# A two-layer graph network on one core: five of ten gate products made in layer 0 instead of four, three banks for the pre-activation, and other chains between the layers and at the end

## The chip, the cores and the metric

One core of a Trainium2 chip runs the kernel. The metric is the device time of an execution in microseconds (us). Five engines work side by side, each in the order of its own instructions: TensorE (PE; its weight loads are PEld), VectorE (DVE), ScalarE (ACT), GpSimd (POOL), and SyncE (SP), which here only starts transfers. They wait for each other through semaphores.

## The reference

2500 nodes with 256 features, 80,000 edges sorted by destination, 64 features and one of 8 types per edge. All in float32.

```python
# layer 0
W = einsum('rb,bio->rio', comp, basis)          # 8 relations from 4 bases
msg = einsum('ni,rio->nro', x, W)[src, etypes]
x1 = layernorm(x + segment_sum(msg, dst) + x @ loop_weight + bias)
# layer 1
ei = concat([x1[src], edge_attr])               # 256 + 64
core = maximum(ei @ W1 + b1, 0) @ W2 + b2
gate = sigmoid(ei @ Wg + bg)
out = segment_sum(gate * core, dst) + x1
out = layernorm(out) * gamma + beta
return layernorm(x1 + out)
```

## The kernel before

Edges are worked on in tiles of 128; five tiles are a group, 125 groups in all. A group's destinations span fewer than 32 nodes, so a group is summed by products with a one-hot matrix of 32 columns and added at the group's base into a transposed sum.

**Layer 0.** GpSimd gathers the source rows of a group, five indirect transfers into a ring of five groups (`gather_x`, L463), and waits for a slot's release (`x_used`), which VectorE gives with the addition of that group (`add`, L1087). VectorE builds a group's one-hot weights (`weigh`: `hot`, then `whot`, L1076). TensorE multiplies (`step`, L780, 20 records a group), and VectorE adds the result to `sumT0`. The basis makes sums for four bases, which TensorE mixes for each node tile of 125 nodes: `mix_x` (L726 to L731: bias, x, loop weight), `mix_sums` (L738) from `stage`, a copy that ScalarE makes of `sumT0`. VectorE takes the statistics and normalizes (`variance0`, `norm0`), TensorE turns x1 (`turn_x1`, L748), ScalarE copies it to `x1T`, TensorE multiplies it with W1 and Wg (`table`, L756), VectorE adds the biases (L1202), and ScalarE's queue stores the rows as `node_table` (L546). So the node part of layer 1's first product and gate is made once a node. The code is written out by hand: `periods` walks steps u of 25 groups, and `node0_at(u, i, lag)` says which node tile's work stands in a step. Node tile 19, the last, follows the last group.

**Spilled gates.** For chunks (two tiles) 2, 4, 7 and 9 of every ten, the edge part of the gate is made in layer 0: SP loads the edge features (`load_spilled`), VectorE splits them into a rounded part and a remainder (`spill`, L1157 and L1159), TensorE multiplies (`spilled_gates`, L769 and L770), VectorE copies the result out (L1154), SP stores it (`store_gates`, L387). One chunk a group, 124 in all; layer 1 loads them again (`load_gates`, L423).

**Layer 1.** Four groups are a quad: 20 tiles, ten chunks, ten ticks; 31 full quads, then one group. GpSimd gathers rows of `node_table` (L478). In a tick k, TensorE works in the order of these three lines (`tick`, from L929):

```python
turn_rows(u)            # L905: four transposes add the gathered part to bank u % 2
edge_products(u + 1)    # L887: edge part; L893, L894: gate half, if it isn't spilled
second_product(u - 1)   # L919 to L921: twelve products with W2
```

ScalarE makes `h_hi`, the rounded relu (L644), the sigmoid (L653) and a seed of b2 in the bank of the second product (L658). VectorE adds the gate parts (L1308), multiplies the message (L1293) and makes the remainder `h_lo` (L1315). Before chunk u+1 may use its bank, `h_lo` of chunk u-1 must have read it:

```python
if not (static(u) and u < 2):
    pe.wait_ge(lo_ready, u - 1)
    pe.wait_ge(pre_ready, u - 1)
```

Once a quad come the sums by destination (`sums`, L859), their copy (`keep`, L636), two transposes (`turn`, L869) and four additions to `sumT1` (L1284), for which VectorE first loads four bases (`bases_of`, L1256). From quad 12 on a quad also finishes one node tile (a beat): `stage_sums` (L601), `turn_sums` (L848), statistics of the sums and of the residual of the tile before (L1220, L1223), the root (`deviation`, L610, which needs another function table than the sigmoid), and `norms` (L619, L624), `scale_by_gamma`, `add_residual`. The last two node tiles follow behind the last group.

## Time and profile before

| | |
|---|---|
| median of 3 runs | 1790.33 us (1788.42 to 1793.42) |
| the profiled execution, its own time | 1794.09 us |
| its span | 1792.3 us |
| busy: TensorE, VectorE, ScalarE, GpSimd | 1526.0, 1317.5, 758.8, 1233.5 us |
| granted TensorE clock, mean | 0.932 |

The span is from the first instruction to the last of the profiled execution. The page shares it into 40 slices of 44.8 us and gives the busy tenths of each. A busy time is no proof of a bound: the chain of waits (each step followed back to what released it) and the timeline say which engine the others stood for. In the trace a buffer's number is left out of its name: `z0_s` is shown as `z_s`, `e0_r` as `e_r`, `x1_s` as `x_s`.

### The profile page before, as it was taken

The numbers are of one execution on the slowest core, as the hardware profiler recorded it, in microseconds if no ns is written. First come the engines' busy times: TensorE is split into PE (matmuls) and PEld (weight loads), VectorE is DVE, ScalarE is ACT, GpSimd is POOL, SyncE is SP. The second block draws the span as 40 slices with busy tenths as digits, with TensorE's granted clock in tenths as the row PEclk, the third lists the DMA queues.
The fourth block names the chain that finished last, engine by engine and source line by source line (L and its number), as shares of the span: only waits on it lengthen the run. The fifth ranks groups of instructions, "written<-read, shape, count | busy, mean of one in ns | idle before, by whom it ended". The sixth has DMA issues, their size and how long they took to land.

```text
span 1792.3 us, 39797 instructions
## 1 busy us (share of the span) xinstructions
PE 1526.0 (85%) x12004; PEld 1405.5 (78%) x12004; DVE 1317.5 (74%) x2875; ACT 758.8 (42%) x1307; POOL 1233.5 (69%) x1257
## 2 busy tenths in 40 slices
PE   4677677768758776777999999999999999999996
PEld 3666566667757766665999999999999999999995
DVE  7567566666666656654788878888888888888886
ACT  3000000000000000001666766667878787878785
POOL 7777777777777777772776666666666666666661
PEclk9788889888888889888999999999999999999998
DMA  6555555555555555554888888787888877777782
GB/s 187 150 167 168 162 167 171 164 161 169 171 155 172 167 158 162 164 161 141 253 263 243 246 249 242 244 248 236 243 244 242 243 242 237 235 237 239 238 241 57
DMA packets 191168, 360.08 MB, mean 201 GB/s; under 512 B 70209, under 2 KB 88590, under 8 KB 191090
## 3 DMA queue, kind: packets, MB, share of 16 engines
q0 software_dynamic: 80000, 245.84, 46.7%
q1 hardware_dynamic: 94664, 97.52, 17.5%
q10 hardware_dynamic: 16426, 15.82, 3.0%
q8 instruction: 32, 0.52, 0.1%
q14 instruction: 46, 0.38, 0.1%
HBM read 316.30 MB, written 42.75 MB: 200 GB/s over the span
## 4 chain that ended last, share of the span: by engine, by line
PE 35%; POOL 29%; issue 17%; DVE 10%; ACT 4%; DVEq 3%; DMA 2%; POOLq 0%; SPq 0%; ACTq 0%
POOL x_rows L463 28%; PE bank L919 5%; PE bank L921 5%; PE bank L920 5%; PE bank L887 5%; PE bank L905 5%; PE bank L859 3%; DVE msg L1293 2%; DVE h_lo L1315 2%; DVEq L1256 2%; PE bank L893 2%; PE bank L894 2%; DVE edge_r L1215 1%; ACT L653 1%; PE bank L780 1%
## 5 line engine op out<-in xcount | busy, mean ns | idle before, releaser
L478 POOL DMA_INDIRECT rows<-node_table,src_slot x625 | 609.4, 975 | 329.1 <-issue 160.1
L463 POOL DMA_INDIRECT x_rows<-in_x,src_slot x625 | 621.2, 994 | 193.3 <-issue 188.9
L780 PE MATMUL bank<-whot,x_rows 128*128 128x128 f32 x2500 | 384.4, 321 | 211.8 <-DMA x_rows<-in_x,src_slot 177.5
L780 PEld LDWEIGHTS bank<-whot,x_rows 128*128 128x128 f32 x2500 | 362.9, 232 | 230.1 <-issue 145.8
L919 PE MATMUL bank<-w_hi,h_hi 128*128 128x256 f32 x1250 | 348.9, 279 | 6.8 <-ACT bank L658 6.8
L921 PE MATMUL bank<-w_hi,h_lo 128*128 128x256 f32 x1250 | 347.2, 278 | 0.0
L920 PE MATMUL bank<-w_lo,h_hi 128*128 128x256 f32 x1250 | 346.8, 277 | 0.0
L644 ACT ACTIVATE h_hi<-bank 128x512 fp32r<-128x512 f32 x313 | 186.2, 595 | 158.8 <-PE bank L905 157.1
L919 PEld LDWEIGHTS bank<-w_hi,h_hi 128*128 128x128 f32 x1250 | 234.6, 188 | 10.0 <-issue 9.9
L1293 DVE TENSOR_TENSOR msg<-rows,bank 128x512 f32<-128x512 f32 x313 | 212.4, 679 | 39.7 <-PE bank L859 35.7
L1315 DVE SCALAR_TENSOR_TENSOR h_lo<-bank,h_hi 128x512 fp32r<-128x512 f32 x313 | 214.6, 686 | 36.6 <-ACT h_hi L644 34.1
L921 PEld LDWEIGHTS bank<-w_hi,h_lo 128*128 128x128 f32 x1250 | 234.7, 188 | 0.0
L920 PEld LDWEIGHTS bank<-w_lo,h_hi 128*128 128x128 f32 x1250 | 234.6, 188 | 0.0
L653 ACT ACTIVATE rows<-rows 128x512 f32<-128x512 f32 x313 | 196.4, 628 | 66.0 <-DVE rows L1308 65.7
L887 PE MATMUL bank<-edge_r,we_hi 128*128 128x256 f32 x626 | 191.1, 326 | 11.4 <-DVE h_lo L1315 6.9
L905 PE MATMUL bank<-ident,rows 128*128 128x128 f32 x1250 | 190.5, 274 | 6.0 <-DMA rows<-node_table,src_slot 6.0
L658 ACT ACTIVATE bank<-b_bc 128x512 f32<-128x512 f32 x313 | 186.7, 597 | 0.0
L1154 DVE COPY z_s<-bank 128x512 f32<-128x512 f32 x124 | 85.3, 688 | 106.1 <-PE bank L770 101.6
L887 PE MATMUL bank<-edge_r,we_lo 128*128 128x256 f32 x626 | 161.9, 282 | 0.0
L905 PEld LDWEIGHTS bank<-ident,rows 128*128 128x128 f32 x1250 | 142.3, 140 | 20.1 <-issue 12.8
L1087 DVE TENSOR_TENSOR sumT<-sumT,bank 128x256 f32 x125 | 52.7, 422 | 138.6 <-PE bank L780 112.3
L1308 DVE TENSOR_TENSOR rows<-bank,rows 128x512 f32<-128x512 f32 x189 | 129.9, 687 | 13.4 <-DMA rows<-node_table,src_slot 7.9
(107 smaller groups left out, 2253.6 us busy)
## 6 DMA issues: line engine op xcount, KB each, us to landing
edge_gates<-z_s SPq DMA_DIRECT2D x124, 256.0 KB, 2.6
z_s<-edge_gates SPq DMA_DIRECT2D x124, 256.0 KB
edge_f<-in_edge_T SPq DMA_DIRECT2D x125, 160.0 KB
x_rows<-in_x,src_slot POOLq DMA_INDIRECT x625
rows<-node_table,src_slot POOLq DMA_INDIRECT x625, 4.3
e_f<-in_edge_spilled_T SPq DMA_DIRECT2D x124, 64.0 KB
node_table<-table_s ACTq DMA_DIRECT2D x20, 250.0 KB
src_slot<-in_src SPq DMA_DIRECT2D x250, 2.5 KB, 4.0
```

The lines of the kernel that those rows point to most:

```text
L463: pool.indirect_dma_start(out=x_rows[:, q * GROUP + j, :], out_offset=None, in_=x, in_offset=bass.IndirectOffsetOnAxis(ap=src_slot[:, q, j ...
L478: pool.indirect_dma_start(out=rows[:, at, :], out_offset=None, in_=h_table, in_offset=bass.IndirectOffsetOnAxis(ap=src_slot[:, four, j:j + ...
L653: act.activation(gates, gates, ACT.Sigmoid).then_inc(gate_ready, 1)
L658: act.activation(by_edge(4, u, ten), b2_bc[:, :].rearrange("p (o d) -> p o d", o=1).to_broadcast([P, width_of(u), D]), ACT.Copy).then_inc( ...
L780: last = pe.matmul(bank[5 + slot][:, c * NB * WIN:(c + 1) * NB * WIN], x_rows[:, q * GROUP + j, c * P:(c + 1) * P], whot[:, slot, j, :, :] ...
L887: last = pe.matmul(bank[ten % 2][:, c * 2 * P:(c * 2 + width) * P], part[:, c * P:(c + 1) * P], edges, start=(c == 0 and part is we_hi), s ...
L905: last = pe.matmul(bank[ten % 2][:, to:to + P], rows[:, at + j, c * P:(c + 1) * P], ident[:, :], is_transpose=True, start=False, stop=(j = ...
L919: pe.matmul(to, hi, w2_hi[:, c, :], start=False, stop=False, skip_group_check=True)
L920: pe.matmul(to, hi, w2_lo[:, c, :], start=False, stop=False, skip_group_check=True)
L921: last = pe.matmul(to, lo, w2_hi[:, c, :], start=False, stop=(c == C - 1), skip_group_check=True)
L1293: dve.tensor_tensor(msg[:, msg_slots(u, ten), :], rows[:, row_slots(u, ten)[1], D:2 * D], by_edge(4, u, ten), ALU.mult).then_inc(msg_ready, 1)
L1315: dve.scalar_tensor_tensor(out=h_lo[:, half, :, 0:wide], in0=pre_turned(u, ten), scalar=0.0, in1=h_hi[:, half, :, 0:wide].bitcast(F32), op ...
```

## The change

**Spilled gates.** Chunks 1, 3, 5, 7 and 9 of ten are spilled, in the first 30 quads: 150 chunks, six in a round of five groups, as pairs in three of the five, in double buffers (`e0_f`, `e0_r`, `z0_s`, banks 3 and 4). Quad 30 spills none.

**Banks.** In layer 1 the pre-activation goes round three banks, and the gate halves that are left have one, bank 3; from quad 30 on it is two and two. A wait is made for the last use of the bank (`last_use`).

**Layer 0's order.** On TensorE a tile's `turn_x1`, `table` and the next tile's `mix_x` stand ahead of a group's products; a group's products start when four of its five gathers are there (`x_last`). On VectorE `norm0` and `table` come at the head of a step. The last tile's `mix_sums` reads `sumT0` itself, and eight products without use follow it (`keep_warm`). The table's rows are stored as 112 and 13.

**Layer 1's ends.** ScalarE runs one sigmoid without use ahead of layer 1. The remainder of a group's edges is made by one instruction. The first normalization becomes two instructions of VectorE (`centre`, and a scaled `add_residual`), none of ScalarE. At the end the last group's messages have slots of their own, its sums are made transposed (`sums_turned`) and added by `add_last`, and the last tile's transposes read `sumT1` itself. The sums of quad 30 stand behind the last second product, the last roots behind the last sigmoid.

```diff
-SPILLED = (2, 4, 7, 9)
+SPILLED = (1, 3, 5, 7, 9)
+SPILL_UNITS = ((0, 1), (2, 3), (4, 5), (), ())
+PRE_BANKS = (0, 1, 2, 0, 1, 2, 0, 1, 2, 1)
...
+        def banks_of(u, ten):
+
+            if static(u) and u >= PER * SPILLED_QUADS:
+                return ten % 2, 3 - ten % 2
+            return PRE_BANKS[ten], None if ten in SPILLED else 3
+
+        def last_use(u, ten, which):
+
+
+            b = banks_of(u, ten)[which]
+            for back in range(1, PER):
+                if static(u) and u < back:
+                    return None
+                if b in banks_of(u - back, (ten - back) % PER):
+                    return back, banks_of(u - back, (ten - back) % PER)[0] == b
...
-                act.dma_start(h_table[nodes(n), :], table_s[0:T, :]).then_inc(table_out, 16)
+                act.dma_start(h_table[bass.ds(n * T, EVEN), :], table_s[0:EVEN, :]).then_inc(table_out, 16)
+                act.dma_start(h_table[bass.ds(n * T + EVEN, T - EVEN), :], table_s[EVEN:T, :]).then_inc(table_out, 16)
...
+            act.activation(unused[:, :], zero[:, :], ACT.Sigmoid)
             split_hi(0, 0)
...
-            def mix_sums(n, half):
+            def mix_sums(n, half, in_place=False):
...
+                    sums = sumT0[:, k, nodes(n)] if in_place else stage[:, k, :]
...
+            def keep_warm(n):
+
+                pe.wait_ge(table_ready, n)
+                for _ in range(8):
+                    pe.matmul(bank[2][:, :], we_hi[:, 0:P], we_hi[:, :])
...
+                    if (n := node0_at(u, i, 4)) is not None:
+                        turn_x1(n)
+                        table(n)
+                        if not (static(n) and n == NT - 1):
+                            mix_x(n + 1)
                     if at := group0_at(u, i):
...
+                def sums_turned():
+
+                    pe.wait_ge(msg_ready, CHUNKS)
+                    pe.wait_ge(hot1_ready, G)
+                    for c in range(C):
+                        for j in range(GROUP):
+                            last = pe.matmul(bank[3][:, c * WIN:(c + 1) * WIN],
+                                             msg[:, QUAD * GROUP + j, c * P:(c + 1) * P], hot1[:, QUAD, j, :],
+                                             start=(j == 0 and c == 0), stop=(j == GROUP - 1), skip_group_check=True)
+                    last.then_inc(last_turned, 1)
...
-                    if not (static(u) and u < 2):
-                        pe.wait_ge(lo_ready, u - 1)
-                        pe.wait_ge(pre_ready, u - 1)
+                    mine = banks_of(u, ten)
+                    for which in range(1 if spilled(u, ten) else 2):
+                        if last := last_use(u, ten, which):
+                            pe.wait_ge(lo_ready if last[1] else pre_ready, u - last[0] + 1)
...
                 if windows == 1:
+                    scale(NT - 2)
+                    centre(NT - 2)
                     add_residual(NT - 2)
                     variance_of_residual(NT - 2)
+                    bases[:] = bases_of(QUADS - 1, QUAD)
+                    for four in range(QUAD):
+                        add(QUADS - 1, four, bases[four], QUAD * (QUADS - 1) + four)
+                    add_last(base_of(G - 1))
                     whole(NT - 1)
```

TensorE behind the last group of layer 0, before: the group's products (`whot`, `x_rows`), node tile 18's transposes and table (`wx`), then tile 19's mixing (`bias_row`, `xT_s`, `stage`), transposes and table.

```order
L780 MATMUL bank<-whot,x_rows 128x128 x10
L748 MATMUL bank<-ident,x_s 128x125 x2
...
L756 MATMUL bank<-wx,x1T 125x512 x2
L726 MATMUL bank<-bias_row,ones_f 125x256
L728 MATMUL bank<-ident,xT_s 125x128 x2
L731 MATMUL bank<-loop_sb,xT_s 125x256 x2
L738 MATMUL bank<-basis_sb,stage 125x256 x8
L748 MATMUL bank<-ident,x_s 128x125 x2
L756 MATMUL bank<-wx,x1T 125x512 x2
```

The same stretch now.

```order
L799 MATMUL bank<-ident,x_s 128x125 x2
L807 MATMUL bank<-wx,x1T 125x512 x2
...
L767 MATMUL bank<-bias_row,ones_f 125x256
L769 MATMUL bank<-ident,xT_s 125x128 x2
L772 MATMUL bank<-loop_sb,xT_s 125x256 x2
...
L833 MATMUL bank<-whot,x_rows 128x128 x10
...
L783 MATMUL bank<-basis_sb,sumT 125x256 x8
L792 MATMUL bank<-we_hi 128x512 x8
L799 MATMUL bank<-ident,x_s 128x125 x2
L807 MATMUL bank<-wx,x1T 125x512 x2
```

Tile 18's transposes and table and tile 19's first three rows have moved ahead of the last group's products; the mixing with sums reads `sumT`, and eight products (`we_hi` alone) stand between it and the last transposes.

TensorE in layer 1 at the turn of a quad, ticks 9 and 0, before: edge products (`edge_r`) of chunks 10 and 11, their gate halves where `we_hi` comes first, and each tick's second product (`w2_hi`).

```order
L887 MATMUL bank0<-edge_r,we_hi 128x256 [waits pre_ready,lo_ready,edge_split]
...
L893 MATMUL bank2<-we_hi,edge_r 128x256
...
L919 MATMUL bank4<-w2_hi,h_hi 128x256 [waits core_seeded,lo_ready]
...
L905 MATMUL bank0<-ident,rows 128x128 [waits row_in0]
...
L887 MATMUL bank1<-edge_r,we_hi 128x256 [waits pre_ready,lo_ready]
...
L893 MATMUL bank3<-we_hi,edge_r 128x256
...
L919 MATMUL bank5<-w2_hi,h_hi 128x256 [waits core_seeded,lo_ready]
```

The same two ticks now.

```order
L965 MATMUL bank0<-edge_r,we_hi 128x256 [waits pre_ready,lo_ready,edge_split]
...
L971 MATMUL bank3<-we_hi,edge_r 128x256
...
L997 MATMUL bank4<-w2_hi,h_hi 128x256 [waits core_seeded,lo_ready]
...
L983 MATMUL bank0<-ident,rows 128x128 [waits row_in0]
...
L965 MATMUL bank1<-edge_r,we_hi 128x256 [waits lo_ready]
...
L997 MATMUL bank5<-w2_hi,h_hi 128x256 [waits core_seeded,lo_ready]
```

Chunk 11, which is chunk 1 of its quad, has lost its gate half; chunk 10 still makes one, in bank 3. Both still wait for `lo_ready`, chunk 10 now for an earlier count, that of the chunk which last used bank 0 four ticks before; the wait of the second product stays.

## Rows read from the trace of the kernel before

**Rows 1.** The page: span, busy slices of TensorE, gathers of layer 0, stores of gates

```profile
span 1792.3 us, 39797 instructions
...
PE   4677677768758776777999999999999999999996
...
L463 POOL DMA_INDIRECT x_rows<-in_x,src_slot x625 | 621.2, 994 | 193.3 <-issue 188.9
...
edge_gates<-z_s SPq DMA_DIRECT2D x124, 256.0 KB, 2.6
```

**Rows 2.** Timeline, end of layer 0: start us, us, engine, line, operation [idle before]

```profile
806.48 0.95 POOL L463 DMA_INDIRECT x_rows<-in_x,src_slot  x1 [0.30 <-issue]
...
807.29 0.28 DVE L1157 CAST e_r<-e_f 64x256 fp32r<-64x256 f32 x1
...
810.04 0.82 DVE L1076 TENSOR_TENSOR whot<-hot,comp_e 128x640 f32<-128x640 f32 x1
...
810.39 1.30 POOL L463 DMA_INDIRECT x_rows<-in_x,src_slot  x1 [0.30 <-issue]
...
817.07 0.95 POOL L463 DMA_INDIRECT x_rows<-in_x,src_slot  x1 [0.30 <-issue]
```

**Rows 3.** Chain of waits across the turn, 815 to 848: start us, us, what

```profile
820.94 3.70 PE bank L780 x20
...
825.72 1.79 PE bank L756 x4
...
829.63 3.47 PE bank L738 x16
...
833.12 0.44 DVE stats L1177
...
836.08 3.43 PE bank L756 x4
...
840.25 5.89 DMA node_table<-table_s
```

**Rows 4.** Busy time by stretch: us; PE, PEld, DVE, ACT, POOL; PEclk; DMA; GB/s

```profile
825.50:827.50 2.00, 2.00 (x7) 0.74 (x6) 1.02 (x2) 0.91 (x1) 0.00 (x0) 1.00 0.10 34
...
836.10:839.50 3.40, 3.39 (x4) 1.13 (x4) 0.00 (x0) 0.00 (x0) 0.00 (x0) 0.57 0.23 50
```

**Rows 5.** Chain of waits, last quads and end, 1740 to 1793

```profile
1753.26 0.44 PE bank L905 x4
...
1755.53 0.44 PE bank L905 x4
...
1758.25 0.44 PE bank L905 x4
...
1764.01 0.44 PE bank L905 x4
...
1769.48 2.29 PE bank L859 x40
...
1787.52 0.60 ACT f_out L619
```

**Rows 6.** One line's instructions: one copy of sums each quad, line 636

```profile
L636 ACT ACTIVATE sum_rows<-bank x32: 373/378/379, 888.0 to 1778.9; 128x256 f32<-128x256 f32 x31, 32x256 f32<-32x256 f32 x1
```

**Rows 7.** Timeline of TensorE around one quad's end, 1521.5 to 1526

```profile
1522.30 0.60 PE L905 MATMUL bank<-ident,rows 128*128 128x128 f32 x4
...
1523.14 0.39 PE L887 MATMUL bank<-edge_r,we_hi 128*128 128x256 f32 x1 [0.25 <-DVE h_lo L1315]
...
1525.53 0.60 PE L905 MATMUL bank<-ident,rows 128*128 128x128 f32 x4
...
1525.89 0.37 PE L887 MATMUL bank<-edge_r,we_hi 128*128 128x256 f32 x1
```

**Rows 8.** Chain of waits in one quad of the second half, 1500 to 1530

```profile
1504.98 1.28 ACT L653
...
1507.54 0.36 PE bank L919
```

More of the change, by code:

```diff
@@ L168, in build @@
         x_in = [sem(f"x_in{q}") for q in range(RING0)]
+        x_last = [sem(f"x_last{q}") for q in range(RING0)]
         x_used = sem("x_used")
@@ L339, in msg_slots, with msgs_of @@
         def msg_slots(u, ten):
-            return slice(ten * WIDE, ten * WIDE + width_of(u))
+            first = QUAD * GROUP if static(u) and u >= PER * QUADS else 0
+            return slice(first + ten * WIDE, first + ten * WIDE + width_of(u))
+        def msgs_of(g, own):
+            return GROUP * (QUAD if static(g) and g == G - 1 else own)
         def row_count(ten, it):
@@ L392, in load0 @@
                     load_src0(q, g, i)
[L393 to L396 removed]
+                for s, half, _ in spills_at(q, i, RING0 + 2):
+                    store_gates(s, half)
+                for s, half, _ in spills_at(q, i, RING0):
+                    load_spilled(s, half)
             for g in range(2 * RING0):
@@ L402, in _ @@
                     load0(q, RING0 * i + q, i)
-            for g in range(G, SPILLS + RING0 + 2):
+            for g in range(G, G + RING0 + 2):
                 load0(g % RING0, g, g // RING0)
             sp.wait_ge(layer0_summed, 1)
-            sp.wait_ge(staged, NT)
+            sp.wait_ge(mixed, NT)
             def load_edges(four, it):
@@ L432, in _ @@
                 if four == 0:
-                    sp.wait_ge(z0_out, 16 * SPILLS)
+                    for half in range(2):
+                        sp.wait_ge(z0_out[half], 16 * (SPILLS // 2))
                     sp.wait_ge(xb_out, 16 * NT)
                 load_gates(four, 0)
+            load_gates(QUAD, 0)
             with sp.Fori(1, NT + 1) as it:
@@ L773, in layer0, with step @@
             def layer0(windows):
-                def step(q, slot, s, first):
+                def step(q, slot, s, first, i):
                     pe.wait_ge(whot_ready, s + 1)
@@ L777, in step @@
                         pe.wait_ge(sum0_added, s - 1)
-                    for c in range(C):
-                        for j in range(GROUP):
+                    for j in range(GROUP):
+                        if j == GROUP - 1 and i is not None:
+                            pe.wait_ge(x_last[q], 16 * (i + 1))
+                        for c in range(C):
                             last = pe.matmul(bank[5 + slot][:, c * NB * WIN:(c + 1) * NB * WIN],
@@ L819, in alone @@
                 def alone(q, g, i):
-                    if (s := spill_at(g, 2)) is not None:
-                        spilled_gates(s)
+                    for s, half, _ in spills_at(q, i, 2):
+                        spilled_gates(s, half)
                     group(q, g, i)
@@ L1095, in time @@
                     def time(u, i):
+                        if (n := node0_at(u, i, 4)) is not None:
+                            norm0(n)
+                        if (n := node0_at(u, i, 5)) is not None:
+                            table(n)
                         if at := group0_at(u, i):
@@ L1105, in time @@
                             release_rows()
-                        spill(PERIOD * i + u)
-                        for lag, work in ((3, variance0), (4, norm0), (5, add_beta), (6, table)):
+                        spill(u % RING0, PERIOD // RING0 * i + u // RING0)
+                        for lag, work in ((3, variance0), (4, add_beta)):
                             if (n := node0_at(u, i, lag)) is not None:
@@ L1130, in group @@
                         settle(dve)
[L1131 removed]
+                        spill(q, i)
                     def whole(n):
@@ L1288, in weigh_messages @@
                     def weigh_messages(u, ten, it):
-                        if ten == 0 and not (static(it) and it == 0):
+                        if ten == 0 and not (static(it) and it in (0, QUADS)):
                             dve.wait_ge(sum1_ready, it if windows == 1 else QUAD * STEPS * it)
```

347 lines of the change are left out of this document (191 added, 156 removed).

## The prediction

> **What bounds the kernel now.** I read the page first. TensorE's slices split the span of 1792.3 us in two: 4 to 8 tenths busy over the first 19 slices (layer 0 and the turn), 9 or more over nearly all the rest (layer 1) [rows 1]. A microsecond taken from TensorE in the second half should therefore show, and one added in the first half need not.
>
> Layer 0 second, in the timeline. GpSimd issues 625 gathers of 994 ns, and what stands before them is 0.30 us of issue [rows 1, 2]: no semaphore holds it. Five gathers a group, 125 groups, 818 us in all: the end of layer 0 is GpSimd's pace, the last gather ending at 818.02 [rows 2].
>
> Third, the chain of waits across the turn. From 818.02 until the last part of the node table has landed at 846.14 everything is a single file: the last group's products, node tile 18's table, node tile 19's mixing, its layernorm, its table, and a store [rows 3]. Fourth, layer 1 by ticks (one tick works on a chunk of two edge tiles, ten make a quad; 31 full quads, as the copy of sums in [rows 6] counts). In the chain the four row transposes open a tick: 1753.26 to 1755.53 is a tick whose next chunk's gate half is spilled, 1755.53 to 1758.25 one that makes it: 2.27 and 2.72 us [rows 5]. The gate half costs 0.45 us. Beyond that TensorE loses time at two places in a quad. Between the transposes and the next edge product it needs 0.36 us where nothing is late (1525.53 to 1525.89) but 0.84 us at tick 9 (1522.30 to 1523.14), where VectorE's h_lo is named as releaser [rows 7]. And in the quads that also carry a node tile's final layernorm, a table load of ScalarE (1.28 us) stands in the chain ahead of the second product at 1507.54 [rows 8].
>
> **The change part by part.**
>
> *Gate halves moved to layer 0.* 30 quads spill five chunks instead of four, and the last full quad none instead of four: 30 x 5 - 31 x 4 = 26 gate halves fewer in layer 1. 26 x 0.45 = 11.7 us off TensorE [rows 5]. The read-back of each on SP's queue (256 KB) replaces nothing, but starts nine or ten ticks ahead of its use; SP waits there for the addition of the same chunk a quad earlier, which comes before the wait for edge data that follows it.
>
> *Three banks.* Before, the edge product of chunk u+1 has to wait for h_lo of chunk u-1. With three banks it waits for chunk u-2 in most ticks; chunks 9 and 1 still wait for two back. At tick 9 the wait of 0.84 - 0.36 = 0.48 us goes [rows 7]. What is late next: the second product of chunk 8, which needs the same h_lo, but it now stands behind a full edge product with gate half (over 0.9 us), so it does not wait. At tick 0 the edge product of chunk 1 needs h_lo of chunk 9, and VectorE has made up only part of its delay: I leave 0.18 us there. Gain 0.30 us in 29 quads, 8.7 us. Bounds: 0 if the whole wait moves to tick 0, 0.48 x 30 = 14.4 us if none is left; 0.30 lies between them, nearer the upper row because a tick of VectorE's work is shorter than the 2.72 us that TensorE needs for an unspilled one. The wait behind the table load stays: the tick before it becomes 0.45 us shorter, but the edge product inside it longer by as much, and ScalarE's order there is untouched.
>
> *Layer 0's extra work.* 26 more chunks: one copy, one cast, one subtraction each on VectorE, four matmuls on TensorE, three DMAs on SP. GpSimd waits for none of it while rows are released within four groups. TensorE now also does a node tile's transposition, table and next mixing ahead of a group's products, waiting for ScalarE in the middle. The cover is that lead of four groups, each 5 x 1.25 us: 25 us. Without it, see the last rival. Layer 1's edge split in one instruction instead of two is small, off TensorE's path but at tick 8 and 9, and counted in the 0.30.
>
> What could cost something is VectorE beside the gathers. A gather at 810.39 took 1.30 us beside the product whot, where one at 806.48 took 0.95 us with a cast e_r in it [rows 2]. All 625 together are 625 x (0.994 - 0.95) = 27 us above that [rows 1]. If the 124 casts and not whot made this, it is 0.22 us each and 26 more cost 5.7 us; if whot did, nothing. One cast that cost nothing is in the rows, so I take 0.6 us for chance collisions, bounds -3 and +5.7.
> The Trainium skill (SBUF — State Buffer, "Who interferes with whom") says that a cast in a two-port mode locks GpSimd out of the shared port for the whole instruction. By it 26 casts of 0.28 us would delay layer 0 by up to 7.3 us, and the total gain would be 25.0 us. The trace does not agree at the place shown: the gather at 806.48 ended in 0.95 us all the same [rows 2].
>
> *The turn.* (a) Node 18's table (1.79 us) and node 19's mixing with x (827.51 to 829.63, 2.1 us) stood behind the last group's products and now stand before them; the copy of sums into a staging tile goes too. The products ended at 824.64, the mixing with sums began at 829.63; I let the former stay and put 0.6 us for the addition between: 829.63 - 825.24 = 4.4 us. Bounds: 2 us if the moved work makes the last group late, since it runs at that moment on an engine which has 6.3 us a group and took 3.70 us for the group alone [rows 3]; 5.5 us if starting on four of five gathers lets it end earlier. (b) Layernorm chain 833.12 to 836.08, unchanged. (c) The last table product took 3.43 us at a granted clock of 0.57, the previous one 1.79 us at 1.00: from 833.10, the end of its mixing, TensorE had been idle while statistics and x1 were made [rows 3, 4]. Eight matmuls without use now fill this idle time: 1.6 us gain; bounds 0, and -1.3 if they overhang at the lower of the two levels, 1.2 GHz. (d) The store of 125 table rows, 250 KB, took 5.89 us to land; 256 KB from 128 partitions land in 2.6 us [rows 1, 3]. It becomes 112 rows and 13 rows: 2.6 + 0.3 for the second issue, gain 3.0 us. Bounds 0 and 3.3.
> The Trainium skill (DMA: Bandwidth & Descriptors, "Why a DMA increments its semaphore by 16 and not by 1") has a transfer use the largest number up to 16 of engines that divides its outer size: 5 for 125, 16 for 112, 13 for 13. By that rule the 2.6 us hold for the 112 rows. But its "Rules for kernel authors" call two transfers to disjoint partitions not worth it, as they share engines; by that alone (d) would be 0 and the total 28.7 us.
> Sum of the turn: 4.4 + 1.6 + 3.0 = 9.0 us. The sigmoid table loaded early is hidden by the first gathers.
>
> *The end.* From tick 0 of the last group (1764.01) to the end of the last f_out (1788.12) it is 24.1 us [rows 5]. The quad's sums (2.29 us, before in the middle of these ticks) move behind the last products and stay in the file. Out of the file go: the table load back to sigmoid ahead of the last chunk's gates, 1.28 us as in [rows 8]; two copies by ScalarE, of the last group's sums and of the staged sums, 0.38 us each [rows 6]; one pair of transposes, 0.22 us as half of four [rows 5]; and the first of two normalizations by ScalarE of the last tile, priced like f_out, 0.60 us [rows 5]. Together 2.9 us. Bounds: 4, since each step also frees a hand-over between engines; 0.5, if the last f_out has to wait for the store of the tile before it, which now comes closer behind, about as long as the 2.6 us that the nearest store takes [rows 1].
>
> **Sum.** 11.7 + 8.7 + 9.0 + 2.9 - 0.6 = 31.7 us. The profiled execution took 1794.1 us around its span of 1792.3, 0.2% above the median of the three runs, so it becomes 1762.4; against the median of 1790.3 it is 1758.6, which I predict.
>
> **Rivals.**
> - *The wait moves instead of shrinking.* VectorE has little spare in the second half; if tick 0 inherits all 0.48 us, the 8.7 go: gain 23.0, 1767.3. For it: VectorE is named as releaser. Against: in tick 0 nothing is split. Chance 0.2.
> - *The wait goes wholly.* 14.4 in place of 8.7: gain 37.4, 1752.9. For it: the edge split gets one instruction shorter exactly there. Chance 0.2.
> - *Casts hold up the gathers.* 5.7 us in place of 0.6: gain 26.6, 1763.7. For it the 27 us above; against it the cast beside a 0.95 us gather. Chance 0.1. By the page on SBUF named above it would be 1765.3.
> - *TensorE becomes layer 0's bound* (slower). Per five groups it must do five group products, six gate halves and a node tile, now with a wait for ScalarE in the middle. The last group's products took 3.70 us, a table 3.43, mixing with sums 3.47 [rows 3]; if the round passed GpSimd's 32 us, each further microsecond costs 25. It decides from 32 + 31.7 / 25 = 33.3 us a round; at 35 us layer 0 grows by 75, and the time is 1834. Against it: TensorE is busy 4 to 8 tenths there [rows 1]. Chance 0.03.
>
> **How the numbers follow.** The forecast has 0.47. From 1752.9 less 5 for the turn's and the end's upper bounds, to 1767.3 plus 5 for their lower ones: the range is 1747 to 1772, which leaves out the slow rival and the tails. About 0.3% (5.4 us) is what a measurement of this kernel can tell from no change. Only the last rival is slower: faster 0.96, same 0.01, slower 0.03.
>
> **What would show it.** Right: quads about 0.8 us shorter in both halves; ticks 0, 2, 4, 6, 8 without a gate half; tick 9's transposes-to-edge time near 0.36 and tick 0's near 0.54; last gather within 3 us of 818; table product at the turn near 1.8 us and its stores landed within 3 us. Wrong: a GpSimd wait on released rows in layer 0, quads shorter by 0.4 only, or a warm-up that ends after x1 is ready.

## The result, and the profile after

The changed kernel takes 1780.0 us (median of 7 runs, 1775.3 to 1783.3), the kernel before 1790.4 beside it: a ratio of 0.993, 95% interval 0.992 to 0.995. It is faster, but by 10 us and not by 32; 1758.6 was predicted and the range ended at 1772.

The profiled execution went from 1792.3 to 1779.4 us of span, 12.9 less. Four marks of the trace cut this into parts: the end of the last layer-0 gather, the first row transposition of layer 1 (tick 0), the same of the last group's first tick (tick 310), and the end.

| stretch | before | after | moved | predicted |
|---|---|---|---|---|
| start to the last gather's end | 818.0 | 827.4 | +9.4 | +0.6 |
| the turn, to tick 0 | 32.7 | 27.8 | -4.9 | -9.0 |
| ticks 0 to 310 | 913.1 | 895.7 | -17.4 | -20.4 |
| tick 310 to the end | 28.4 | 28.4 | 0.0 | -2.9 |

Each of the four parts came out worse than was forecast. Of the 18.8 us that are missing, the first accounts for 8.8, the turn for 4.1, the ticks for 3.0 and the end for 2.9. Before is one profile here; another with the same layer 0 (e2 below) had its last gather end at 821.8, and seven with the changed layer 0 at 823.7 to 828.2. The means, 819.9 and 826.1, lie 6.2 us apart: layer 0 lost 9.4 us in this pair and about 6 on average.

The page of the changed kernel, its span and its gathers of layer 0 (busy us, mean ns of one, idle before):

```profile
span 1779.4 us, 40260 instructions
...
L504 POOL DMA_INDIRECT x_rows<-in_x,src_slot x625 | 631.0, 1010 | 192.9 <-issue 186.1
```

The mean gather grew from 994 ns [rows 1] to 1010: 625 x 16 ns = 10 us, all of the loss. The timeline at the end of layer 0 shows at which gathers (start us, us, engine, line, operation):

```profile
814.26 0.42 DVE L1245 TENSOR_TENSOR e_r<-e_f,e_r 64x256 fp32r<-64x256 f32 x1
814.39 1.11 POOL L504 DMA_INDIRECT x_rows<-in_x,src_slot  x1 [0.30 <-issue]
...
816.88 0.82 DVE L1157 TENSOR_TENSOR whot<-hot,comp_e 128x640 f32<-128x640 f32 x1
817.17 1.35 POOL L504 DMA_INDIRECT x_rows<-in_x,src_slot  x1 [0.30 <-issue]
...
826.50 0.95 POOL L504 DMA_INDIRECT x_rows<-in_x,src_slot  x1 [0.30 <-issue]
```

A gather that starts inside the subtraction e_r (line 1245) takes 1.11 us, one inside whot 1.35. Sorted by what VectorE ran when a gather started, the excess over 0.945 us went from 18.8 to 22.3 us for whot (77 and 79 gathers) and from 4.7 to 9.5 for the subtraction (40 and 62 gathers). 30 gathers before and 29 after started inside a cast, and lost 0.02 us each.

So the subtraction makes half of the growth in this pair, 4.8 of 9.8 us. The other half stands mainly at whot (3.5) and hot (1.5), which run as often as before. Over the two profiles with layer 0 as before and the seven with it changed, the means grew by 2.6 (subtraction), 2.3 (whot) and 1.3 us (hot). Why gathers lose more at instructions that were not added has not been shown; the change also moved VectorE's work within a step.

The chain of waits across the turn, which answers to [rows 3]:

```profile
831.91 2.25 PE bank L833 x20
...
834.75 3.73 PE bank L783 x16
...
838.51 0.44 DVE stats L1263
...
841.82 2.00 PE bank L807 x4
...
843.84 0.70 DVE table_s L1288
...
844.56 0.35 ACTq L588
...
844.94 4.70 DMA node_table<-table_s
```

From the last gather's end to the statistics it is now 11.1 us instead of 15.1, the last table product takes 2.00 us at a granted clock of 1.00 instead of 3.43 at 0.57, and the store in two parts lands 5.1 us after the addition's end, against 5.9 before.

TensorE's timeline in one quad of the second half, which answers to [rows 5] and [rows 7]; the first three rows open ticks:

```profile
1505.63 0.60 PE L983 MATMUL bank<-ident,rows 128*128 128x128 f32 x4
...
1507.95 0.60 PE L983 MATMUL bank<-ident,rows 128*128 128x128 f32 x4
...
1510.76 0.60 PE L983 MATMUL bank<-ident,rows 128*128 128x128 f32 x4
...
1513.11 0.60 PE L983 MATMUL bank<-ident,rows 128*128 128x128 f32 x4
1513.46 0.36 PE L965 MATMUL bank<-edge_r,we_hi 128*128 128x256 f32 x1
...
1515.92 0.60 PE L983 MATMUL bank<-ident,rows 128*128 128x128 f32 x4
1516.41 0.39 PE L965 MATMUL bank<-edge_r,we_hi 128*128 128x256 f32 x1
```

At tick 9 transposes and edge product are 0.35 us apart (1513.11 to 1513.46), at tick 0 0.49: the waits moved as forecast (0.36 and 0.54). But a tick without gate half takes 2.32 us and one with it 2.81, where before it was 2.27 and 2.72 [rows 5]. Each tick became 0.05 to 0.09 us longer, without any wait in it. The 256-column matmuls of the second product now start 117.3 ns apart instead of 115.3, at a granted clock of 1.00 in both. Quads became 0.55 and 0.65 us shorter (29.02 to 28.47 in the first half, 29.75 to 29.10 in the second), where about 0.8 was forecast.

The chain of waits at the end, which answers to [rows 5]:

```profile
1751.16 0.44 PE bank L983 x4
...
1762.37 0.60 ACT f_out L665
1762.99 0.49 DVE f_z L1329
1763.63 0.50 DVE f_z L1335
1764.15 0.44 DVE f_stats L1305
...
1764.91 0.19 DVEq L1345
...
1766.43 0.23 DVE sumT L1379
...
1774.67 0.60 ACT f_out L665
```

From 1751.16 to the end of the last f_out at 1775.27 it is 24.1 us, as before. In the file stand now the normalization of node tile 17, the residual and statistics of tile 18 and four register loads (DVEq, 1764.91 to 1766.4), all ahead of the additions of the last quad's sums at 1766.43.

### The profile page after: what moved, and what is told of

Same layout as the page of the kernel before. It is cut to its first block, busy times and chain, and to the rows that moved or that the text cites. A ratio compares the mean times of both kernels' runs of the same rounds, so it can differ in the third digit from the quotient of the medians.

```text
span 1779.4 us, 40260 instructions
## 1 busy us (share of the span) xinstructions
PE 1517.8 (85%) x12020; PEld 1400.9 (79%) x12020; DVE 1346.9 (76%) x2827; ACT 748.7 (42%) x1283; POOL 1251.1 (70%) x1257
## 4 chain that ended last, share of the span: by engine, by line
PE 34%; POOL 29%; issue 16%; DVE 11%; DMA 4%; ACT 3%; DVEq 2%; POOLq 0%; SPq 0%; ACTq 0%
POOL x_rows L504 29%; PE bank L997 5%; PE bank L999 5%; PE bank L998 5%; PE bank L965 5%; PE bank L983 5%; DVE msg L1388 3%; PE bank L833 3%; DMA x_rows<-in_x,src_slot 2%; PE bank L925 2%; DVE h_lo L1410 2%; DVE edge_r L1300 2%; DVE rows L1403 1%; PE bank L971 1%; PE bank L972 1%
## 5 line engine op out<-in xcount | busy, mean ns | idle before, releaser
L520 POOL DMA_INDIRECT rows<-node_table,src_slot x625 | 617.2, 988 | 298.2 <-issue 166.7
L504 POOL DMA_INDIRECT x_rows<-in_x,src_slot x625 | 631.0, 1010 | 192.9 <-issue 186.1
L833 PE MATMUL bank<-whot,x_rows 128*128 128x128 f32 x2500 | 372.9, 315 | 210.2 <-DMA x_rows<-in_x,src_slot 196.8
L833 PEld LDWEIGHTS bank<-whot,x_rows 128*128 128x128 f32 x2500 | 354.3, 227 | 228.0 <-issue 185.6
L577 ACT ACTIVATE std<-mv,eps 125x1 f32<-125x1 f32 x20 | 5.9, 295 | 389.6 <-DVE mv L1266 389.6
L567 ACT ACTIVATE stage<-sumT 128x1000 f32 (+1 forms) x19 | 19.7, 1038 | 309.7 <-DVE sumT L1168 309.7
```

The costliest lines, as they stand in the source:

```text
L504: pool.indirect_dma_start(out=x_rows[:, q * GROUP + j, :], out_offset=None, in_=x, in_offset=bass.IndirectOffsetOnAxis(ap=src_slot[:, q, j ...
L520: pool.indirect_dma_start(out=rows[:, at, :], out_offset=None, in_=h_table, in_offset=bass.IndirectOffsetOnAxis(ap=src_slot[:, four, j:j + ...
L833: last = pe.matmul(bank[5 + slot][:, c * NB * WIN:(c + 1) * NB * WIN], x_rows[:, q * GROUP + j, c * P:(c + 1) * P], whot[:, slot, j, :, :] ...
```

## Experiments

Theories, after the two traces: in layer 0, gathers wait for VectorE's instructions with two inputs in SBUF, and the subtraction is one (rival: any load on VectorE, or the casts); in layer 1, the tiles' new places in SBUF slow TensorE down (rivals: more traffic of stored gates, three banks); at the turn, the store shares the DMA engines with the loads of stored gates (rival: it needs that long by itself); at the end, work that was moved is queued ahead of the last sums (rival: hand-overs set the length). All ratios are to the kernel before, run beside each. e3, e6, e7 and e10 were executed once, so they are read by their traces and not by their times.

**e3, the subtraction made a copy.**

```diff
-dve.tensor_tensor(e0_r[DE:P, half, :], e0_f[:, half, :], e0_r[0:DE, half, :].bitcast(F32), ALU.subtract)
+dve.tensor_copy(e0_r[DE:P, half, :], e0_f[:, half, :])
```

> The changed kernel with the subtraction that makes the lower half of e0_r in layer 0 (two inputs in SBUF) replaced by a copy of e0_f (one input in SBUF); left out is the remainder of the edge values of stored chunks. Theory 'two SBUF inputs': a gather that starts while VectorE runs an instruction with two inputs in SBUF waits for its end; 62 gathers started beside this subtraction in the changed kernel and lost 9.5 us together, so the last gather ends at 818 to 819 instead of 827.4, and gathers that start beside the copy lose 0.03 us or less. Rival 'VectorE's load': gathers are slowed by any instruction of VectorE, or by the casts: the last gather stays at 825 or later, as the same number of instructions runs for about as long.

The page's row of the gathers and the timeline of two casts with the gathers that start in or beside them:

```profile
L504 POOL DMA_INDIRECT x_rows<-in_x,src_slot x625 | 618.6, 990 | 193.1 <-issue 187.7
```

```profile
804.87 0.29 DVE L1245 CAST e_r<-e_f 64x256 fp32r<-64x256 f32 x1
805.02 0.95 POOL L504 DMA_INDIRECT x_rows<-in_x,src_slot  x1 [0.30 <-issue]
```

The last gather ended at 815.1, 12 us earlier, a little more than expected. 54 gathers started inside the copy and lost 0.017 us each. VectorE ran as many instructions as before, and the casts among them, so load and casts are out of it. The copy is shorter than the subtraction (0.29 against 0.42 us); that it is the two inputs and not the length, e5 shows, where the subtraction stays.

**e4, hot in PSUM, and e5, all three.** e4 puts hot into a bank of its own and sends the stored chunks through one bank instead of two. e5 needs no bank: it uses, ahead of time, the one that the same group's products or the same chunk's gates fill later. The main lines of e5:

```diff
+hot = bank[5 + slot][:, 0:GROUP * WIN].rearrange("p (j w) -> p j w", j=GROUP)
+type_hot = bank[5 + slot][:, GROUP * WIN:GROUP * (WIN + NR)].rearrange("p (j r) -> p j r", j=GROUP)
+e0_p = bank[3 + half][0:DE, 0:WIDE * P]
+dve.tensor_copy(e0_p, e0_f[:, half, :])
-dve.tensor_tensor(e0_r[DE:P, half, :], e0_f[:, half, :], ...)
+dve.tensor_tensor(e0_r[DE:P, half, :], e0_p, ...)
```

> The changed kernel with the tile hot of layer 0 kept in a PSUM bank, so that the product whot reads one input from PSUM and one from SBUF; the bank is freed by sending both halves of the stored gate chunks through one bank, one after the other. Theory 'two SBUF inputs': the gathers that start beside whot (79 of them, 22 us together) lose nothing any more; the last gather ends at about 805 instead of 827.4 and the time is near 1758. Rival 'VectorE's load': whot takes as long as before and delays the gathers as before, the last gather at 825 to 830. Second rival: VectorE is slower with an input in PSUM or waits for the single bank, and layer 0 becomes longer than 830.

> The changed kernel with each of VectorE's large two-input instructions of layer 0 reading one input from PSUM: hot and type_hot lie in the PSUM bank that the same group's products fill later, and the edge values are copied to the bank that the same chunk's gates fill later before the subtraction. No wait for another engine is added, but 150 copies of about 0.3 us. Theory 'two SBUF inputs': of the 40 us that gathers lose in the changed kernel 22 (whot), 10 to 12 (the subtraction) and 3 (comp_prod) go; the last gather ends at 789 to 795 instead of 827.4, the turn stays as long, and the time falls by 33 to 38 us, to 1742 to 1747. Rival 'VectorE becomes the bound': with 45 us of copies more VectorE falls behind the gathers, which then wait for released rows; the last gather or the turn ends at most 15 us earlier.

e4: 1778.2 us where about 1758 was expected, ratio 0.991 (0.989 to 0.993). Its last gather ended at 805.4, as the theory had it; 77 gathers started inside whot and lost 0.003 us each. But layer 1 began at 852.7, only 3 us earlier than in the changed kernel: VectorE waited 82 us for TensorE at the single bank, as the row of its copies shows (last column), and was late at the end of layer 0. The turn took 47.3 us instead of 27.8, so the gain was lost there.

```profile
L1239 DVE COPY z_s<-bank 128x512 f32<-128x512 f32 x150 | 103.2, 688 | 83.1 <-PE bank L821 82.1 <-DMA edge_gates<-z_s 1.0
```

e5: 1751.0 us, ratio 0.976 (0.974 to 0.978), a gain under the 33 to 38 us expected. The page's row, and the timeline of a gather that starts inside the subtraction:

```profile
L504 POOL DMA_INDIRECT x_rows<-in_x,src_slot x625 | 595.8, 953 | 193.3 <-issue 187.7
```

```profile
780.05 0.42 DVE L1254 TENSOR_TENSOR e_r<-bank,e_r 64x256 fp32r<-64x256 f32 x1
780.20 0.95 POOL L504 DMA_INDIRECT x_rows<-in_x,src_slot  x1 [0.30 <-issue]
...
791.61 0.95 POOL L504 DMA_INDIRECT x_rows<-in_x,src_slot  x1 [0.30 <-issue]
```

The same subtraction with one input in PSUM does not delay a gather that starts in it: 59 lost 0.001 us each, and 84 in whot less than that. The last gather ends at 792.6, and of 40 us that the gathers lost 5 are left. The turn gave 4.6 us back (32.4 instead of 27.8): VectorE's last copies, casts and subtractions stand ahead of tile 18's statistics, and its table product ran 3.61 us at a granted clock of 0.54 (the seventh column of this row of busy times, 796.8 to 800.4).

```profile
796.80:800.40 3.60, 3.60 (x5) 1.22 (x5) 3.09 (x6) 0.00 (x0) 0.00 (x0) 0.54 0.13 49
```

The Trainium skill (SBUF — State Buffer, "Who interferes with whom") says that a VectorE instruction with two inputs in SBUF contends with a GpSimd instruction that reads SBUF, and one with at most one does not outside the faster modes. These runs agree, with 0.15 us a gather for the subtraction and 0.28 for whot; its rule on casts, which the prediction weighed, shows 0.02 us here.

**e1 and e2, 32 bytes of unused columns.** The allocation of tiles shows what the diff does not: the new tile `unused` and the moved tiles shifted h_hi, h_lo, edge_r and msg. e1 shifts the changed kernel's by 32 bytes, e2 those of the kernel before.

```diff
-unused = sb("unused", [P, 1])
+unused = sb("unused", [P, 9])
```

```diff
-eps = sb("eps", [P, 1])
+eps = sb("eps", [P, 9])
```

> The changed kernel with the new one-column tile ahead of the edge tiles made 36 bytes wide instead of 4, so that h_hi, h_lo, edge_r, msg and rows start at 32 above a multiple of 64 bytes again, as in the kernel before; not one instruction differs. Theory 'place in SBUF': the 256-column matmuls of layer 1, which stand 117.3 ns apart in the changed kernel and 115.3 ns in the kernel before, come back to 115.3; some 180 of them a quad give 0.37 us a quad, so quads of 28.47 and 29.10 us become about 28.1 and 28.75, and the time falls by 11 us to 1769. Rival 'more traffic': the spacing grew because 5 instead of 4 stored chunks a quad are read back, or because three banks are in use: nothing moves, 1780 within 3 us.

> The kernel before with its epsilon tile made 36 bytes wide instead of 4, which shifts all tiles behind it by 32 bytes, so that h_hi, h_lo, edge_r and msg start at a multiple of 64 bytes, as in the changed kernel; nothing else differs. Theory 'place in SBUF': the 256-column matmuls of layer 1 go from 115.3 to about 117.3 ns apart and the time grows by 11 us, to 1801. Rival 'more traffic': no change, 1790 within 3 us.

e1: ratio 0.994 (0.991 to 0.996), which is not to be told from the changed kernel's 0.993; but its matmuls stand 119.8 ns apart, and its quads of 28.66 and 29.25 us are longer than 28.47 and 29.10, not shorter. e2: ratio 1.005 (1.003 to 1.007), matmuls 117.0 apart, ticks 0 to 310 in 919.4 us instead of 913.1. Both differ from their base by nothing but a place, and both changed the spacing, so the place matters; the rule "32 above a multiple of 64" is refuted by e1.

e2 also bears on the turn. Its last table product, in the chain of waits and in the busy times, has no extra products ahead of it and the same idle time of TensorE as in the kernel before (2.09 us and 0.47):

```profile
839.10 2.00 PE bank L756 x4
```

```profile
839.10:841.10 2.00, 1.98 (x4) 0.67 (x4) 0.00 (x0) 0.00 (x0) 0.00 (x0) 1.00 0.25 72
```

It took 2.00 us at a granted clock of 1.00. So the 3.43 us at 0.57 were not a fixed cost of the code before, and nothing here shows that the eight products without use gained the 1.4 us.

**m1, TensorE alone.** It issues `pe.matmul(bank, h[:, 128 columns], w[:, 256 columns])` in the second product's pattern, from one large tile at the byte addresses of the four kernels. Here h is the operand that a weight load puts into the engine, and w, the matrix W2, the one that moves past it.

> A kernel of its own, which computes nothing of the reference: TensorE alone runs the second product's pattern (12 pairs of weight load and 256-column matmul) with the weights w2 at their place and h_hi, h_lo at the four places that they had in the four kernels: byte 106208 (before), 106240 (before shifted), 113920 (changed), 113952 (changed and shifted); then the same once more while VectorE adds and ScalarE copies 128x512 tiles without a pause; then with h moved in 32 steps of 32 bytes. Theory 'own reads': TensorE's weight load and its moving operand meet in SBUF, and the place alone decides: 115, 117, 117 and 120 ns apart already with TensorE alone, and a pattern over the 32 steps. Rival 'neighbours': alone all places give 113 ns, and the differences appear only beside VectorE and ScalarE. Second rival 'not the place': one spacing in all stretches, so that the order of the kernel's code or its timing decides.

Busy time by stretches of 10 us, one in each place (us; PE, PEld, DVE, ACT, POOL, each with the number of instructions; granted clock; DMA; GB/s). The rows shown are before's place, the changed one and e1's with TensorE alone, and the first and last again beside VectorE and ScalarE:

```profile
49.00:59.00 10.00, 10.00 (x87) 10.00 (x86) 0.00 (x0) 0.00 (x0) 0.00 (x0) 1.00 0.01 2
...
72.00:82.00 10.00, 10.00 (x87) 10.00 (x86) 0.00 (x0) 0.00 (x0) 0.00 (x0) 1.00 0.01 2
83.00:93.00 10.00, 10.00 (x86) 10.00 (x85) 0.00 (x0) 0.00 (x0) 0.00 (x0) 1.00 0.00 0
95.00:105.00 10.00, 10.00 (x90) 10.00 (x90) 10.00 (x18) 9.99 (x19) 0.00 (x0) 1.00 0.01 2
...
129.00:139.00 10.00, 10.00 (x86) 10.00 (x85) 10.00 (x18) 10.00 (x20) 0.00 (x0) 1.00 0.00 0
```

By the starts of the instructions: 117.8, 117.8, 117.8 and 119.9 ns in the first pass over the four places, 113.3, 116.6, 116.6 and 120.0 in the second. With h moved in steps of 32 bytes and the other engines idle the spacing runs from 113.4 to 120.0 and repeats every 8 steps, that is every 256 bytes. So TensorE alone is faster or slower by the place of h, and "neighbours" falls as the whole cause. For the places of the kernel before and of the changed one it is not out: with TensorE alone both gave 117.8, in the first pass and again at the later steps of the sweep that repeat them, and they differed, 113.3 against 116.6, only while VectorE and ScalarE worked. The ticks of the kernel before show both spacings. What decides between them, the neighbours or what TensorE ran just before, is open.

m1 moved h alone and left w where it was. Counted from w modulo 256, h lay at 192 in the kernel before, 224 in the changed one and in e2, 0 in e1; that the distance counts, and not the place of h by itself, has not been shown. With h_hi at 64 and h_lo at 192 it was 113.4 or 113.5 at all four places tried. The Trainium skill (SBUF — State Buffer, "Who interferes with whom") gives TensorE two independent read ports, for the moving operand and the weights, and says that it never waits on anyone. m1 shows that this does not make its pace independent of the place: with no other engine at work the same instructions take up to 6% longer by the place alone.

**e9, the places chosen.**

```diff
-unused = sb("unused", [P, 1])
+unused = sb("unused", [P, 57])
+sb("ahead", [P, 32])      # ahead of h_hi
+sb("between", [P, 32])    # between h_hi and h_lo
```

> The changed kernel with 480 bytes of unused columns put between its tiles, no instruction changed: against the weights w2 and we, counted in multiples of 256 bytes, h_hi now lies 64 bytes off, h_lo 192, edge_r 192 (changed kernel: 224 each). TensorE alone ran this pattern of the second product 113.4 ns apart at each of four such places, and the changed kernel's 116.6 to 117.8. Theory 'own reads': the second product's matmuls, 117.3 ns apart in the changed kernel, come to 113.4 to 114; 120 of them a quad give 0.47 us, the edge products some 0.1; as in the two shifted kernels half to three quarters of it reach the quad, so quads of 28.47 and 29.10 us become 28.1 to 28.2 and 28.7 to 28.8, the time 9 to 13 us less than 1780. Rival 'neighbours decide in the kernel': the spacing stays over 116, the time at 1777 to 1783.

Ratio 0.989 (0.987 to 0.992); spacing 114.2 and 114.6 ns in the two halves. The ticks, in TensorE's timeline:

```profile
1500.11 0.60 PE L985 MATMUL bank<-ident,rows 128*128 128x128 f32 x4
1502.83 0.60 PE L985 MATMUL bank<-ident,rows 128*128 128x128 f32 x4
1505.12 0.60 PE L985 MATMUL bank<-ident,rows 128*128 128x128 f32 x4
```

2.72 and 2.29 us, where the changed kernel has 2.81 and 2.32. Quads of 28.14 and 28.96 us instead of 28.47 and 29.10: ticks 0 to 310 take 5.7 us less, under the 9 to 13 expected, as part went into waits at ticks 8 and 0 (0.11 and 0.06 us a quad in the first half).

**e11, two banks.** `PRE_BANKS = (0, 1, 0, 1, 0, 1, 0, 1, 0, 1)`.

> The changed kernel with two banks for the pre-activation instead of three, all else as changed. The prediction's step: the third bank takes 0.30 us a quad out, 8.7 us in all; then quads grow from 28.47 and 29.10 to about 28.8 and 29.4, the time to 1789, and tick 9's edge product waits for h_lo again. If the third bank gave more, as the traces of before and after suggest (0.51 us less at tick 9, 0.08 at tick 8, nothing at tick 0), quads grow by 0.5 and the time by 15 us. Rival 'the gate halves did it': with every other step without gate half VectorE is on time for two banks too, and the time stays within 3 us of 1780.

Ratio 0.998 (0.997 to 0.999); quads 28.88 and 29.39 us, ticks 0 to 310 12.1 us longer than in the changed kernel. Tick 9 waits again:

```profile
1519.83 0.60 PE L983 MATMUL bank<-ident,rows 128*128 128x128 f32 x4
1520.63 0.38 PE L965 MATMUL bank<-edge_r,we_hi 128*128 128x256 f32 x1 [0.19 <-DVE h_lo L1410]
```

So the rival that the gate halves alone remove the wait falls. Of the 12.1 us, 2.6 stand in the first quad, which took 30.3 us instead of 27.7; but that quad took 27.6 to 32.8 us in the profiles with three banks. The other 30 quads took 9.5 us more, so the third bank is worth about 9.5 us, a little over the 8.7 of the prediction.

**e6, the gate loads first, and e10, one store.** e6 issues the five loads of stored gates ahead of the wait for x1's store; e10 goes back to `h_table[nodes(n), :]` in one transfer.

```diff
-for four in range(QUAD):
+load_edges(0, 0)
...
+load_gates(0, 0)
+load_edges(1, 0)
+for j in range(1, len(SPILLED)):
+    load_gates(j, 0)
+sp.wait_ge(xb_out, 16 * NT)
+for four in range(2, QUAD):
     load_edges(four, 0)
...
-        sp.wait_ge(xb_out, 16 * NT)
-    load_gates(four, 0)
-load_gates(QUAD, 0)
```

> The changed kernel with the five loads of stored gates for the first quad issued at once, ahead of the wait for the store of x1, so that they are under way from about 1 us after the last mixing instead of beside the node table's last store and the first gathers. Theory 'beside the loads': the table's store, which took 5.1 us from the end of the table's addition in the changed kernel, takes 3 to 3.5, and the first gathered rows, which came 4.8 us after the first gather's start, come after 3.8; from the last gather to the first layer-1 transposition 25 us instead of 27.8. Rival 'the store itself': 125 rows in two parts need 5 us whatever runs beside them, and the distance stays at 27 to 28.

> The changed kernel with each node tile's table stored by one transfer of 125 rows again. The prediction's step: the split is worth 3.0 us at the last tile; then the store lands 3 us later than in the changed kernel (4.7 us from the second issue, 5.1 from the addition's end). What the trace of the packets suggests: the last packets wait on one DMA engine behind a 16 KB load of instructions (0.9 to 1.0 us), which hits one transfer as well as two; then it lands 5 to 6 us after the addition's end, within 1 us of the changed kernel.

The store in the chain of waits of e6:

```profile
843.36 4.44 DMA node_table<-table_s
```

And the addition and the store in the chain of waits of e10:

```profile
845.04 0.70 DVE table_s L1287
845.76 7.21 DMA node_table<-table_s
```

e6: with no gate load beside it the store still lands 4.8 us after the addition's end, against 5.1. The turn takes 25.2 us, 1 under the five profiles that have the changed kernel's turn and its layer 0 (26.4 to 28.5), but the first quad took 29.4 us instead of 27.7, and from the last gather's end to the second quad it is 54.6 us, within the 54.4 to 57.0 of those five. The collision with the loads is at most a small part. In the packets of e6 the first row left 1.8 us after the issue, and most had gone after another 1.5; the last waited on one DMA engine, behind a 16 KB load of instructions of 0.88 us.

e10: 7.2 us in one transfer, between the 8 that the prediction's step asks for and the 5 to 6 of the other view. Over all profiles of these kernels the one transfer lands 5.9, 7.1 and 7.2 us after the addition's end, the two parts 4.2 to 5.4 in ten. The split is worth about 1.7 us. The packets show where: in one transfer at most 6 or 7 of the 125 rows are under way at once, and from the first to the last it takes 3.5, 4.5 and 4.9 us (before, e2, e10); in two parts up to 13 to 19 are, and it takes 1.4 to 2.5 us (six profiles). What stands ahead of the first row and behind the last comes to 2.4 to 2.8 us in both forms (before, e2 and e10; changed and e6), and the split does not touch it. Why the rows of one transfer take 3.5 us in one profile and 4.9 in another is open.

**e7, three orders at the end.** ScalarE runs `finish(NT - 2)` before `keep(QUADS - 1, P)`; VectorE runs `bases_of(QUADS - 1, QUAD)` right after `scale(NT - 2)`; TensorE runs `turn` before `sums_turned`.

> The changed kernel with three orders changed at the end: ScalarE normalizes node tile 17 before it copies the last quad's sums, VectorE loads the four base registers right after the scale of tile 18, and TensorE turns the last quad's sums before it makes the last group's. Theory 'queued behind': in the changed kernel the end took as long as before (28.44 us from the first transposition of the last group's first tick to the end of the span, 28.43 before) since the normalization of tile 17 stood in ScalarE's queue behind that copy, and with it 1.9 us of tile 18's work and 1.5 us of register loads stood on VectorE ahead of the additions; with the new order 25.2 us. Rival 'hand-overs': the chain of semaphores sets the length, and it stays over 27.5.

The chain of waits of e7:

```profile
1745.80 0.44 PE bank L983 x4
...
1758.67 0.23 DVE sumT L1379
...
1766.91 0.60 ACT f_out L665
```

From 1745.80 the additions begin after 12.9 us instead of 15.3, and the last f_out ends after 21.7 instead of 24.1; to the end of the span 26.0 instead of 28.4, over the expected 25.2. The queue order had cost 2.4 us.

**e8, all of it:** e5, e7 and the places of e9.

> All that the runs so far gave, in one kernel: the changed kernel with VectorE's inputs of layer 0 in PSUM, the three orders at the end, and the places of the next run. Expected from the parts: 30 us under the changed kernel for layer 0, 2.4 for the end, 9 to 13 for the places if they hold: 1735 to 1742, a ratio of 0.968 to 0.971 to the kernel before. Rival 'places do nothing': 1748 to 1750, ratio 0.974 to 0.976.

1739.7 us beside 1792.3, ratio 0.970 (0.967 to 0.972): 53 us under the kernel before and better than both.

```profile
span 1740.8 us, 40557 instructions
```

## Why the prediction was wrong, point by point

- *What bounds the kernel* held: layer 0 is GpSimd's pace, the turn a single file, layer 1 TensorE's. (Five gathers take 6.5 us by the mean of 0.994 us and 0.30 of issue, not 6.3; nothing hangs on it.)
- *Layer 0's extra work* failed, and it is the largest miss: 0.6 us predicted, 9.4 measured, about 6 on average. The step asked whether casts or whot made gathers late and bounded the casts; the third instruction that each stored chunk adds, the subtraction, was counted as an instruction and never looked at beside a gather. It takes two inputs from SBUF like whot, and 150 of them, mostly in pairs, caught 62 gathers for 9.5 us, 4.8 more than before (e3, e5). The trace of before could have told: 40 gathers had started in one of its 124 and lost 4.7 us. "If whot did, nothing" was wrong too: whot runs as often as before, and the gathers lost 3.5 us more at it, for a reason that no run isolates. The rival that casts hold up gathers had about the right size by luck, for the wrong instruction.
- *Gate halves:* right, by the tick lengths. 26 x 0.47 us (the gate half's four matmuls in the changed kernel, by their starts) = 12.2, against 11.7. No run takes this part out alone.
- *Three banks:* right mechanism and nearly the right size: about 9.5 us by e11 against 8.7. Tick 9's wait went, 0.14 us stayed at tick 0, as forecast with 0.18; tick 8's 0.07 was not counted.
- *Not in the prediction at all:* TensorE's matmuls moved from 115.3 to 117.3 ns apart, since tiles changed places. The same shift in the kernel before cost 6.3 us of its ticks (e2); places that bring 114.4 gave 5.7 back (e9). Together 12.2 + 9.5 - 6.3 = 15.4, against 17.4 measured in the ticks; the 2 us between are not assigned, and the first quad alone varies by more.
- *The turn:* (a) holds, 4.0 us against 4.4. (c) has the right number, 1.4 against 1.6, but its mechanism is not shown: in e2 the same product ran in 2.00 us without the eight products. (d) failed: 3.0 predicted, 0.8 measured between the two profiles and about 1.7 by the split itself. More rows at once, the mechanism, is what the packets show; the price of 2.6 us was wrong. It came from stores on another queue in the middle of layer 0; here the transfer takes 4.4 us even with no gate load beside it (e6). The first gathered rows then came 4.8 us after the first gather's start instead of 3.8, and the steps from statistics to table product were 0.35 us longer.
- *The end* failed: 2.9 predicted, 0.0 measured. What was struck from the file was struck rightly, but the step did not ask what the last quad's sums are now queued behind: on ScalarE their copy stands ahead of tile 17's normalization, on VectorE tile 18's work and the register loads stand ahead of them. e7 gets 2.4 us back by order alone.
- *The rivals:* neither the one that the wait moves nor that it goes wholly happened; TensorE never bound layer 0. The range left out the true time: its upper end was built from the terms of banks, turn and end, and added neither the 5.7 us bound given for layer 0 nor, being on no list, the loss by places.

## What to carry to other kernels

When work is added beside a GpSimd that issues gathers, list VectorE's instructions by how many inputs each takes from SBUF and look up what gathers that start in each kind lose; an input through a PSUM bank that is idle until its own use removes the loss. When a change adds or moves a tile, compare the addresses of TensorE's operands, not only its instructions: the place of the loaded operand modulo 256 bytes was worth up to 6% of a matmul's spacing in m1, and some 6 us of this kernel. When work leaves a chain, write down for each engine what the rest of the chain is then queued behind. Before a step that varies from one execution to the next is credited to a change, look for a trace that lacks the change and has the gain all the same, as e2 does here.

## What the runs showed of the hardware that I had not expected

- A GpSimd gather that starts while VectorE runs an instruction with both inputs in SBUF waits for it: on average 0.15 us for 0.42 us of subtraction, 0.28 for 0.82 of whot; with one input in PSUM, 0.003 or less. A whole layer 0 went from 1010 to 953 ns a gather.
- With the other engines idle, pairs of weight load and 256-column fp32r matmul start 113.4 to 120.0 ns apart at a granted clock of 1.00, by the place of the loaded operand modulo 256 bytes (m1). At one place the spacing was 117.8 alone and 113.3 beside VectorE and ScalarE; why is open.
- A 250 KB store of 125 rows landed 4.2 to 7.2 us after its data was ready. In one transfer at most 7 rows were under way at once, as 112 and 13 rows up to 19. In e6 a load of instructions held one of its DMA engines for 0.88 us.
